# Graph attention on eight cores: eleven masks instead of sixteen ahead of the first main unit, blocks one behind another

**Profiler page.** The page is one execution under the profiler, slowest core; times in us unless marked ns, Lnnn a source line. Parts: engine busy times, 40 slices in busy tenths (PEclk is TensorE's granted clock), DMA queues, the critical chain, the costliest instruction groups (busy, mean ns, idle before and its releaser), DMA issues. The chain is left out here.

```text
span 223.2 us, 4459 instructions; the slowest of 8 cores (220.0 to 223.2 us)
## 1 busy us (share of the span) xinstructions
PE 164.4 (74%) x1702; PEld 134.6 (60%) x1702; DVE 183.1 (82%) x397; ACT 168.2 (75%) x400; POOL 20.6 (9%) x27
## 2 busy tenths in 40 slices
PE   0569902413424259969999999979999999999970
PEld 0349902101201038757888888767898888988850
DVE  1139989999999999799999999999999894599234
ACT  2029999999998999789999999789947296267010
POOL 7000020000000000520000000033002200032001
PEclk9999985555555557997999999999999999999996
DMA  1999999999999999875545591000000000000000
GB/s 31 307 310 336 341 352 321 329 333 354 349 336 338 341 312 319 315 254 206 186 192 188 211 298 60 3 3 3 23 3 0 26 0 0 3 1 12 15 0 23
DMA packets 8628, 39.27 MB, mean 176 GB/s; under 512 B 928, under 2 KB 3360, under 8 KB 4512
## 3 DMA queue, kind: packets, MB, share of 16 engines
q1 hardware_dynamic: 8608, 39.00, 51.6%
HBM read 38.47 MB, written 0.52 MB: 175 GB/s over the span
## 5 line engine op out<-in xcount | busy, mean ns | idle before, releaser
L543 ACT ACTIVATE tested<-banks,sdz 128x512 fp8e4<-128x512 f32 (+1 forms) x200 | 99.1, 719 | 0.0
L489 PE MATMUL banks<-T,WB 128*128 128x256 fp8e4 x512 | 63.6, 279 | 4.3 <-DVE T L735 4.1
L489 PE MATMUL banks<-T,WD 128*128 128x256 fp8e4 x512 | 62.7, 276 | 0.0
L489 PEld LDWEIGHTS banks<-T,WB 128*128 128x128 bf16 x512 | 49.9, 100 | 14.3 <-issue 7.1
L489 PEld LDWEIGHTS banks<-T,WD 128*128 128x128 bf16 x512 | 51.0, 100 | 6.6
L440 PE MATMUL banks<-C,WE 128*32 128x256 fp8e5 (+1 forms) x512 | 23.9, 335 | 34.6 <-DVE C L720 25.5
L735 DVE SCALAR_TENSOR_TENSOR T<-C,tested 128x512 uint32<-128x512 uint32 x64 | 42.4, 706 | 5.2 <-ACT tested L543 4.5
L440 PEld LDWEIGHTS banks<-C,WE 128*32 128x32 bf16 x512 | 13.6, 111 | 43.9 <-DVE C L720 30.7
L543 ACT ACTIVATE C<-banks,sdz 128x256 fp8e4<-128x256 f32 (+1 forms) x66 | 27.8, 658 | 0.0
L686 DVE TENSOR_SCALAR V<-xT_all 128x2048 uint8<-128x2048 int32 x17 | 21.0, 1236 | 0.0
L549 ACT COPY WB<-banks 128x768 f32<-128x768 f32 (+2 forms) x12 | 8.7, 734 | 14.1 <-DVE sdz L660 13.5
(11 more groups left out here) (90 smaller groups left out, 114.6 us busy)
## 6 DMA issues: line engine op xcount, KB each, us to landing
xT_all<-adj SPq DMA_DIRECT2D x17, 1024.0 KB, 12.7
adj<-adj SPq DMA_DIRECT2D x15, 1024.0 KB, 14.3
xT_all<-xT SPq DMA_DIRECT2D x7, 512.0 KB, 12.3
xT_all<-xT SPq DMA_DIRECT2D x2, 256.0 KB, 6.0
xN<-x SPq DMA_DIRECT2D x1, 512.0 KB, 14.0
out<-xN SPq DMA_DIRECT2D x4, 128.0 KB, 2.0
E<-WT SPq DMA_DIRECT2D x1, 64.0 KB, 1.7
W_wide<-W SPq DMA_DIRECT2D x1, 64.0 KB, 2.8
```

The lines of the kernel that those rows point to most:

```text
L489: last = nc.tensor.matmul(acc_of(n, side), weights[:, k, :, part], chunk(masks[:, m % RT, :], c).bitcast(fp8), start=(first and c == 0 and ...
L543: return nc.scalar.activation(dst, src, ACT.Relu, scale=BIG, bias=dbig[:, k:k + 1], saturate=False)
```

**Starting point.**

- time, median of 3 runs: 224.04 us (223.88 to 224.46)
- the profiled execution: time, span of its slowest core: 225.02 us, 223.2 us
- busy: TensorE, VectorE, ScalarE, GpSimd: 164.4, 183.1, 168.2, 20.6 us
- bytes read from HBM: 38.47 MB
- last matmul ends: 216.6 us

**Task.**

```python
h = x @ W                                              # 8192 x 128
e = leaky_relu((h @ a_src)[:, None] + (h @ a_dst)[None, :], 0.2)
valid = (adj > 0) & (h.sum(axis=1) != 0)[None, :]
att = softmax(where(valid, e, -1e9), axis=1), 0 where not valid
L = valid.sum(axis=1)
attention = where(att >= 1e-4, att, 0) * L[:, None]    # 0 in a row whose largest att is not above 1e-4
out = layernorm(x + elu(h + attention @ h))
```

**Change tried.** Block 1's branch tests for groups 0 to 4 move from ahead of the main units to block 0's main units of the same groups, in pairs with their threshold tests. The first main unit is at step 12 instead of 15, and the blocks' main units run one block behind another. VectorE makes the products of groups 2 and 5 that ScalarE made; the lists of which step has weight units and VectorE's own tests are new, and so are some offsets of a block's row work.

```diff
--- before.py
+++ after.py
@@ -28,10 +28,10 @@
 CH = 8
 NG = N // (P * CH)
 NC = N // P
-FIRST_MAIN_STEP = 15
-RUNS = ((0, (0, 1, 2, 3)), (1, (0, 1, 2)), (0, (4, 5, 6, 7)), (1, (3, 4, 5, 6, 7)), (2, (0, 1, 2, 3, 4, 5, 6, 7)),
-        (3, (0, 1, 2, 3, 4, 5, 6, 7)))
-NO_MASK_STEPS = (10, 21, 35, 37, 38)
+FIRST_MAIN_STEP = 12
+RUNS = ((0, (0, 1, 2, 3, 4, 5, 6, 7)), (1, (0, 1, 2, 3, 4, 5, 6, 7)), (0, ()), (1, ()), (2, (0, 1, 2, 3, 4, 5, 6,
+        7)), (3, (0, 1, 2, 3, 4, 5, 6, 7)))
+NO_MASK_STEPS = (10, 33, 34, 35, 36, 39)
 NADJ_OWN = 3
 NADJ = 7
 NV = 2
@@ -42,45 +42,46 @@
 XP = N // NXP
 X_PIECES = ((0, 0, XP // 2), (0, XP // 2, XP)) + tuple((q, 0, XP) for q in range(1, NXP))
 GATE_TRIO, GATE_PIECE = 2, 4
-S_ROWS_BEHIND = 1
+S_ROWS_BEHIND = 2
 WARM_BEFORE, WARM_BEHIND = 0, 0
 TRIO = 3
 WIDE = F + 4
 NT = -(-NC // TRIO)
 OWN_X_AFTER = 20
 
-EARLY_PAIRS = 4
-EXPS_AFTER = 3
-DVE_EARLY = (5, 7, 6, 4, 3, 1, 0, 0)
-HOLD_STATS = (15, 17, 20, 22, 24, 26, 27, 28, 30, 32, 37)
-ACT_PER_PAIR, DVE_PER_PAIR = 1, 3
+FIRST_EARLY_PAIR = 5
+EXPS_AFTER = 4
+DVE_EARLY = (6, 6, 7, 4, 1, 1, 0, 0)
+HOLD_STATS = ()
+ACT_PER_PAIR, DVE_PER_PAIR = 0, 3
 LOG_0_BEHIND = 4
-PRODUCTS_ON_ACT = (2, 3, 4, 5, 6, 7)
-ACT_PRODUCTS_EARLY = ((2, 0), (2, 1), (3, 0), (3, 1), (4, 0), (4, 1), (5, 0), (5, 1))
-ACT_HALVES_AFTER = {15: ((6, 0),), 16: ((6, 1),), 17: ((7, 0),), 18: ((7, 1),)}
-UNITS = {3: 2, 4: 4, 5: 4, 6: 6, 7: 7, 8: 8, 9: 8, 10: 8, 11: 10, 12: 13, 13: 14, 14: 14, 15: 14, 16: 16, 17: 16,
-         18: 17, 19: 17, 20: 17, 21: 20}
-DVE_TESTS = {30: 3, 34: 2, 41: 3, 36: 1, 44: 6, 19: 4, 26: 3, 33: 2, 39: 3, 23: 1, 35: 4, 31: 1, 38: 5, 45: 2, 42: 4, 43: 4, 17: 1, 37: 4, 20: 1, 24: 2}
+PRODUCTS_ON_ACT = (3, 4, 6, 7)
+ACT_PRODUCTS_EARLY = ((3, 0), (3, 1), (4, 0), (4, 1), (6, 0), (6, 1), (7, 0), (7, 1))
+ACT_HALVES_AFTER = {}
+UNITS = {3: 4, 4: 5, 5: 5, 6: 6, 7: 6, 8: 8, 9: 8, 10: 14, 11: 15, 12: 18, 13: 18, 14: 19, 15: 22, 16: 24}
+DVE_TESTS = {30: 3, 36: 2, 19: 2, 33: 5, 25: 1, 22: 2, 35: 1, 32: 2, 31: 1, 38: 3, 45: 3, 21: 1, 43: 6, 28: 2, 20: 3, 24: 3}
 COPY_ACC_CHUNKS = (1, 5)
-AT_COPY, AT_SCALE, AT_ELU, AT_NORM, AT_OUT = 3, 3, 4, 5, 6
+AT_COPY, AT_SCALE, AT_ELU, AT_NORM, AT_OUT = 3, 3, 4, 5, 8
 
 MAIN_ORDER = [(n, g) for n, groups in RUNS for g in groups]
 STEPS = FIRST_MAIN_STEP + NB * NG
 NM = NB * NG
+EARLY = 2 * NG - FIRST_EARLY_PAIR
 
 
 def mask_order():
 
-    order, steps = [(n, g) for n in (0, 1) for g in range(NG)], []
+    order = [(0, g) for g in range(NG)] + [(1, g) for g in range(FIRST_EARLY_PAIR, NG)]
+    steps = []
     for q in range(STEPS):
         m = q - FIRST_MAIN_STEP
         if q in NO_MASK_STEPS:
             continue
-        if len(steps) < 2 * NG:
+        if len(steps) < EARLY:
             steps.append(q)
-        elif len(order) < NM:
+        elif m >= 0 and len(order) < NM:
             g = MAIN_ORDER[m][1]
-            units = [(n, g) for n in (2, 3) if (n, g) not in order and (n - 2, g) in MAIN_ORDER[:m + 1]]
+            units = [(n, g) for n in (1, 2, 3) if (n, g) not in order and (n < 2 or (n - 2, g) in MAIN_ORDER[:m + 1])]
             if units:
                 order.append(units[0])
                 steps.append(q)
@@ -94,13 +95,13 @@
 LAST_MAIN = [max(m for m, unit in enumerate(MAIN_ORDER) if unit[0] == n) for n in range(NB)]
 STAT_ORDER = sorted(range(NM), key=lambda k: (MASK_ORDER[k][0], k))
 LAST_MASK = [STEP_OF_MASK[max(STAT_ORDER[:(n + 1) * NG])] for n in range(NB)]
-COPY_SUMS_AT = [LAST_MASK[n] + late for n, late in enumerate((1, 1, 2, 2))]
-FACTORS_AT = [LAST_MASK[n] + late for n, late in enumerate((1, 1, 2, 3))]
-THRESHOLDS_AT = [LAST_MASK[n] + late for n, late in enumerate((2, 1, 2, 3))]
-ROWS_AT_PE = [LAST_MASK[n] + late for n, late in enumerate((0, 0, 1, 1))]
-ROWS_BEHIND_STATS = (True, True, True, False)
-THRESHOLD_AT_PE = [LAST_MASK[n] + late for n, late in enumerate((6, 1, 2, 3))]
-LOG_AT = [(LAST_MASK[n] + late, c) for n, (late, c) in enumerate(((0, 4), (2, 6), (4, 0), (4, 2)))]
+COPY_SUMS_AT = [LAST_MASK[n] + late for n, late in enumerate((1, 1, 1, 1))]
+FACTORS_AT = [LAST_MASK[n] + late for n, late in enumerate((1, 1, 1, 2))]
+THRESHOLDS_AT = [LAST_MASK[n] + late for n, late in enumerate((1, 2, 1, 2))]
+ROWS_AT_PE = [LAST_MASK[n] + late for n, late in enumerate((0, 0, 0, 0))]
+ROWS_BEHIND_STATS = (True, True, True, True)
+THRESHOLD_AT_PE = [LAST_MASK[n] + late for n, late in enumerate((4, 2, 1, 1))]
+LOG_AT = [(LAST_MASK[n] + late, c) for n, (late, c) in enumerate(((0, 0), (3, 4), (3, 4), (3, 0)))]
 
 THR = 1e-4
 SLOPE = 0.2
@@ -205,7 +206,7 @@
         THR_AT = (4, 0, 4, 0)
         THR_SB = (3, 0, 3, 0)
         S_AT = (0, 1, 2, 3)
-        S_SB = (None, None, 1, 2)
+        S_SB = (None, 0, 1, 2)
         row_ps = [row_of[:, at, :].rearrange("p (t m) -> p t m", m=P) for at in THR_AT]
         pair_banks = [banks[:, lo:hi + 1:hi - lo, :] for lo, hi in ((2, 3), (4, 5), (6, 7))]
 
@@ -312,12 +313,7 @@
             return DVE_TESTS.get(q, 0)
 
         def paired(q):
-            return STEP_OF_MASK[2 * NG] <= q and q in MASK_OF_STEP
-
-        def uppers_before(k):
-
-            n, g = MASK_ORDER[k]
-            return g + 1 if n == 0 or g < EARLY_PAIRS else NG + g - EARLY_PAIRS + 1
+            return STEP_OF_MASK[EARLY] <= q and q in MASK_OF_STEP
 
         def masks_of(k):
             n, g = MASK_ORDER[k]
@@ -550,8 +546,7 @@
                                           made[:, :, :, 0:F])
                 last.then_inc(h_saved, 1)
 
-            uppers = [((0, 1), k) for g in range(EARLY_PAIRS) for k in act_chunks(g)] + [
-                ((n,), k) for n in (0, 1) for g in range(EARLY_PAIRS, NG) for k in act_chunks(g)]
+            uppers = [((0,) if g < FIRST_EARLY_PAIR else (0, 1), k) for g in range(NG) for k in act_chunks(g)]
             tested_early = [0]
 
             def early_uppers(count, chunks):
@@ -586,8 +581,8 @@
                 between(q, 0)
                 if m == FIRST_MAIN[n]:
                     act.wait_ge(thr_ready, n + 1)
-                    if n >= 2:
-                        act.wait_ge(t_done, LAST_MAIN[n - 2] + 1)
+                    if n:
+                        act.wait_ge(t_done, FIRST_EARLY_PAIR if n == 1 else LAST_MAIN[n - 2] + 1)
                     nc.scalar.copy(row_sb[:, THR_SB[n], :], row_of[:, THR_AT[n], :]).then_inc(thr_copied, 1)
                 wait(act, t_done, m - NR + 1)
                 if paired(q - NR):
@@ -620,7 +615,7 @@
                 save_h(pair)
                 early_uppers(ACT_PER_PAIR, 2 * TRIO * (pair + 1))
             act.wait_ge(s_made, 2)
-            nc.scalar.copy(row_sb[:, 1:3, :], row_of[:, 2:4, :]).then_inc(s_copied, 1)
+            nc.scalar.copy(row_sb[:, 0:3, :], row_of[:, 1:4, :]).then_inc(s_copied, 1)
             early_uppers(EXPS_AFTER, NC)
             act.wait_ge(args_ready, 1)
             for k, (dst, arg, scale) in enumerate(((Bt, argB, 1.0), (Dt, argB, SLOPE), (At[:], argA, 1.0),
@@ -673,7 +668,9 @@
                     k = mine[tested_early[0]]
                     g, c = divmod(k, CH)
                     dve.wait_ge(dneg_made, pairs_for(k + 1))
-                    last = vec.tensor_scalar(C[:, :, g, c * B:(c + 1) * B], early_row, dneg[:, k:k + 1], float(INF),
+                    tested_for = 1 if g < FIRST_EARLY_PAIR else 2
+                    last = vec.tensor_scalar(C[:, 0:tested_for, g, c * B:(c + 1) * B],
+                                             early_row[:, 0:tested_for, :], dneg[:, k:k + 1], float(INF),
                                              ALU.is_gt, ALU.mult)
                     if c == DVE_EARLY[g] - 1:
                         last.then_inc(upper_dve, 1)
@@ -707,8 +704,8 @@
                 wait(dve, tests_dve, sum(dve_tests(q) > 0 for q in range(m + FIRST_MAIN_STEP + 1)))
 
             def branch_masks(k):
-                if k < 2 * NG:
-                    dve.wait_ge(upper_made, uppers_before(k))
+                if k < EARLY:
+                    dve.wait_ge(upper_made, MASK_ORDER[k][1] + 1)
                     wait(dve, upper_dve, sum(DVE_EARLY[g] > 0 for g in range(MASK_ORDER[k][1] + 1)))
                     upper = by_chunk(masks_of(k))
                 else:
```

**Predicted.** The prediction took TensorE's chain of main units, started and fed masks by VectorE, as the bound. With the last mask about unmoved, two fewer units behind it gave 7.3 us, less two for block 0 waits: 219.0 us, range 215.0 to 224.0.

**Outcome.** The edit cost 2.6% of the run time.

| | before | after |
|---|---|---|
| time, median of 3 runs | 224.04 us (223.88 to 224.46) | 230.75 us (229.10 to 231.12) |
| ratio, 95% interval | | 1.0265 (1.0193 to 1.0336) |
| profiled execution: time, span of its slowest core | 225.02, 223.2 us | 231.12, 229.3 us |
| busy: TensorE, VectorE, ScalarE, GpSimd | 164.4, 183.1, 168.2, 20.6 us | 167.6, 179.8, 167.2, 25.3 us |
| last matmul ends (slowest core) | 216.6 us | 222.7 us |

The change made the kernel slower by 6.7 us, while VectorE and ScalarE have less work in all.

What follows compares the result with a forecast made beforehand.

Steps and rivals of the forecast that it cites:

- TensorE's chain of main units follows VectorE, and the end follows the chain: From the first main unit on: TensorE near its limit, ending sooner only if VectorE starts it sooner with masks in time.
- The first cut comes 6.5 us sooner: VectorE's queue ahead of the first cut shrinks, so that cut moves from 80.30 us to near 73.8 us.
- The 5.2 us for three masks: Ahead of the first cut, 14 mask steps become 11, each 1.73 us for a mask and the next adjacency test.
- 1.2 us for one weight unit more: Ahead of the first cut, one more weight unit enters VectorE's queue and costs 1.2 us.
- The 2.5 us for shorter early tests: Ahead of the first cut, twenty-four early tests shrink from two blocks to one, saving an estimated 2.5 us in all.
- VectorE gets 13.4 us more between first cut and last mask, of which idle time takes up 4: Up to the last mask: masks 5.2, cuts 2.6, weight units 3.6, about five tests 2.0 us; 4 us subtracted for idle time.
- So the last mask comes at about the same time: End of VectorE's mask stretch: 86 + 13.4 - 4 us from the first cut ends near 169 us, about as before.
- Two main units fewer after the last mask are worth 7.3 us: Behind the last mask, 11 main units are left instead of 13, which saves 7.3 us.
- The rival, clock falling back in block 0: Block 0 units wait for VectorE; some three run at half clock, giving 227 us; chance of slower 0.16.
- the 2 us already taken off for waits: In block 0, weights and masks compete for VectorE; two us taken off the gain, leaving 5 us faster.
- The forecast's small chance of a slower kernel: For the whole kernel, the prediction gave slower a chance of 0.16, against 0.76 for faster.

**Why the prediction was wrong.**

The prediction was 219.0 us (215.0 to 224.0); measured are 230.75 us. The main cause of the outcome: between the first cut and the last mask VectorE got 13.6 us more work (busy 77.9 us before, 91.5 after) and had as much idle time as before (5.8 and 6.1 us), so that this stretch grew by 14.0 us (83.7 to 97.6 us), while the path ahead of the first cut became only 1.4 us shorter and the path behind the last mask 6.6 us. 14.0 - 1.4 - 6.6 = 6.0 us later for the last matmul; all are medians of eight cores.

- *TensorE's chain of main units follows VectorE, and the end follows the chain.* Right. With the mask sums issued in pairs, which spares TensorE time, the kernel took 230.80 us, and TensorE only waited more for cuts (9.2 us instead of 7.2, medians of eight cores). After the change the profile shows no wait of VectorE for TensorE from the first cut to the last mask.
- *The first cut comes 6.5 us sooner.* Failed: 1.4 us (3.9 sooner behind the x phase, which ended 2.5 later). The 5.2 us for three masks less 1.2 us for one weight unit more is what was measured behind the x phase, 3.9 us. The 2.5 us for shorter early tests were not there: the x phase ends 0.6 us behind TensorE's last matmul on x, before and after alike, and TensorE's main run of these matmuls takes 13.3 us before and also with the shortened tests, once the matmul named next is back in its place. So the tests were not on the path, and with them shortened VectorE waited for TensorE. And the x phase ended 2.5 us later, which the prediction did not see though the diff shows it: one matmul moved from the time in which TensorE waits for x to behind that wait. With that one put back alone the x phase ended 1.8 us sooner and the kernel took 228.19 us; what the other 0.7 us are is not shown.
- *VectorE gets 13.4 us more between first cut and last mask, of which idle time takes up 4.* The first number held, 13.6 us, though in part by luck: masks, adjacency tests, cuts and weight units came as counted, but two more tests of VectorE's own instead of five, and 1.8 us of row work of one more block that the sum did not have. The second failed, and with the first cut it is the dearest step: no idle time was filled, so all that was added came out at the last mask. Of the 6.1 us of idle time after, 2.6 us are 0.2 us between a cut and the mask that waits for it, thirteen times; before the change they were there too (2.6 to 2.8 us), and nothing ran in them.
- *So the last mask comes at about the same time.* This did not follow even from the prediction's own numbers. Before, the last mask was at 164.1 us in the profiled core, not at the 166 us that 80.3 + 86 gave; 169 would have been 5 us later. With it at 169.2 us and the 45.9 us that followed, the last matmul would have ended at 215.1 us, 1.5 us sooner than 216.6, not 5.
- *Two main units fewer after the last mask are worth 7.3 us.* Right in kind; 6.6 us measured.
- *The rival, clock falling back in block 0.* It did not happen: in the profiled core the granted clock is at its full level (1.00) from the second main unit on, and TensorE's first unit at half speed (3.57 us for a half unit) is there before and after alike. Three units at half speed would by the same rows have cost 9.9 us (six halves, 1.65 us each), which gives the rival's 227 us only without the 2 us already taken off for waits. The forecast's small chance of a slower kernel came true by another way than the one it named.

What the sum left out altogether is ScalarE. It is not what made the stretch grow: after the change no cut of block 0 waits for its tests in any of the eight cores. But it is full right behind VectorE. With four of VectorE's product units cut to an eighth and the matmul put back, the kernel still took 227.14 us, since VectorE then waited 0.7 and 1.2 us for ScalarE's paired tests of 0.58 us. With ScalarE's tests made one block wide in four of block 0's units as well, it took 224.37 us, the time of before (ratio 1.0005, 0.9975 to 1.0036), though with less work than the kernel before does. The Trainium skill (ScalarE: Activation LUTs, "What ACT_TABLE_LOAD costs") gives about 280 ns and 0.833 ns an element for such an instruction, 93 ns of it overlapped back to back; an estimate from that for 512 elements is 0.61 us, near the measured 0.58 us.

That fewer masks ahead is a loss by itself is not what was shown, nor is it ruled out. Three masks with their adjacency tests took 5.1 us ahead of the first cut and 5.3 us between the main units, so moving them alone should cost little. With sixteen early again and everything else left in, the cores' spans were 235.0 to 240.4 us against 225.2 to 229.3 us, but in part through late thresholds and five weight units more ahead of the first cut than before the change. By the same count the loss is what came with the move: the four product units that VectorE took over from ScalarE cost 4.8 us of its queue (1.2 ahead of the first cut, 3.6 behind it) and the later x phase 2.5 us, while the 6.6 us saved behind the last mask are paid back in part by the cuts of two more main units and one more block's row work ahead of it (4.6 us): 4.8 + 2.5 + 4.6 - 6.6 = 5.3 of the 6.0 us. ScalarE's paired tests are what keeps a smaller load on VectorE from helping. How the last 3.7 us of gain, with both loads lightened, divide between VectorE's products and ScalarE's width is not shown: shortening the products alone let ScalarE hold the queue, and narrowing ScalarE's tests alone was not run.

**What to carry to other kernels.**

When work moves from ahead of a full pipeline into it, price it twice: what it really frees where it leaves (nothing, if another engine sets the pace there), and what it adds to the busiest queue where it arrives, with no credit for idle time made of short dependent waits. Then look at the engine that is second: if it is full in the same units, relief of the first alone buys little (here 1.0 us of 4). And read a one-character constant in a diff (here, behind which group a matmul is issued) like any other move of work.

**What the runs showed of the hardware.**

Mask sums use TensorE in tiles of 32 columns, main units in tiles of 128. A unit of main matmuls takes 3.49 us from start to start; with one mask's sums behind it 4.15 us, with two masks' sums (in the run with paired sums) 4.58 us: 0.66 us for one alone, 0.55 us each in pairs. So going from one tiling to the other and back seems to cost about 0.2 us each time (2 x 0.66 - 1.09). The Trainium skill (TensorEngine Tiling (Array Packing), "Key Properties") says that changing the tiling mode drains TensorE; these rows agree with that, but do not show the drain itself.

After the change, three f32 matmuls of the x phase (six records) took 1.69 us in core 3 and 0.94 us in core 0 of the same execution, while the granted clock is shown as 1.00 in both; the f32 matmul of 512 columns behind them took 1.91 and 1.02 us. What differs between the two cores is not shown by the profile; it is about 1.5 us on the path of the x phase, and part of the spread of the cores' spans.
